# Running means by scans, inverse roots by ln and exp, own tokens' similarity from class projections, and an earlier third load

## The chip, the cores and the metric

The kernel runs on the 8 cores of one Trainium2 chip. Each core takes half of the queries of one of four sequences, and no core talks to another. The metric is the device time of the slowest core, in microseconds (us). Engines: PE is TensorE (matmul), PEld its weight loads, DVE is VectorE, ACT is ScalarE, POOL is GpSimd, SP issues DMAs.

## The reference

```python
x = L0_attn_x                                  # (4, 2048, 256)
xn = layernorm(x)
# attention 1, 16 heads of 16, causal; v = xn
y1 = (beta * softmax_causal(q1 k1) + alpha * I - gamma * running_mean) @ v     # q1, k1 from W_attn
# attention 2: each token has a class, and attends to keys of its own class
q, k, v = xn @ W_qkv
sim = mean over heads of (qg/|qg|) . (q/|q|)   # per token, qg is g_info[0, 0]
sim = (sim - sim.min()) / (sim.max() - sim.min()); pos = sim > 0.9   # over all four sequences
y2 = masked_attention(q, k, v, pos)            # 5 register tokens see both classes
out = x + y1 + y2 @ W_proj + b_proj
```

## The kernel before

**First part (`prepare`, lines 214 to 505).** Each core loads its own 2048 tokens (`xn`, 16 tiles of 128) and all tokens of the chip transposed (`x_t`, 16 blocks of 512; blocks 0 to 3 are its own). For the similarity it needs, per block, queries (projections by centred weights `w_c`, two jobs m = 0, 1 of 128 channels), their squares (ScalarE), the norms (a product of the squares with `head_ones`) and the dots with `qg`. Four blocks share one PSUM tile of norms and one of dots. Blocks 0 to 7 are done here, 8 to 15 in the second part. Meanwhile VectorE normalises `xn` (line 477), TensorE turns it (32 transposes, line 358), and ScalarE copies the turned tokens to `xn_t`. The running mean of every second tile (8 tiles, `OWN`) is made by 22 products of 256 columns (lines 368 to 372) on `xn` and on sums that GpSimd adds up (`acc`, lines 419 to 426); VectorE adds it to `base` (line 502). The inverse root of the norms is a ScalarE square root (line 394), a VectorE reciprocal (line 191) and one Newton step of four operations (`refine_rsqrt`); the last product gives the similarity term (line 193). A barrier of all engines ends the part.

**Second part (`attend`).** Projections of keys and queries, for the causal attention (CAUSAL) and for the class attention (CLASS), are split into three bf16 parts (high, mid, low: 24 "splits"), stored to DRAM by SP and loaded back as operands `ops_kt`, `ops_qt` in groups of four heads, in three buffers. The first six splits go by ScalarE, VectorE, ScalarE, GpSimd; the other 18 go from the bank by two ScalarE casts, and GpSimd subtracts twice. `JOBS` fixes the order of projection jobs: splits, similarity jobs ("x"), values ("v"), the mean over heads. Each job is two halves of one matmul call, and a bank of PSUM (`att_score`) is given free by ScalarE.

Attention goes over 8 groups (4 causal, 4 class) of two units of 512 queries. Each unit first needs the row maxima: "items", pairs of score products (line 1285) into three slots of PSUM, read by VectorE (line 1582), 832 products in all. When a unit's maxima are in, its softmax runs: score products (line 1353), exp on ScalarE (line 1498), products with the values (line 1387).

**The order.** `attend_plan` searches, at build time, one order of all events by a table of costs (`EVENT_COST` and the figures in `Pace`); each engine runs its events in that order. The plan places items between the jobs of the second part, and the events "dots", "norms", "terms" (the second inverse root), "edges" to "query_classes" (VectorE's work on the classes), "fill" and "load" behind the jobs named in `after`. An engine waits by semaphores, in program order.

## Time and profile before

| | us |
|---|---|
| runs | 756.21, 758.81, 830.32; median 758.81 |
| profiled execution | 749.93 |
| its span, slowest core (7) | 747.8, granted clock 0.998 |
| core 5 | 747.6, granted clock 1.000 |
| PE busy | 715.9 (96%) |
| DVE busy | 607.0 (81%) |
| ACT busy | 476.8 (64%) |
| POOL busy | 86.8 (12%) |

The profiled execution is 2.1 us longer than the span of its slowest core. Matmuls are pipelined and their ends are modelled, so that rows of PE overlap a little; the start of the next row tells when an operation was really over. A row of PE counts the passes: an f32 product shows as two rows, a transpose or a bf16 product as one. In the rows below `att_slot`, `att_score` and `att_o_ps` are PSUM tiles; `prob` also holds `xn`, `xn_t` and the split parts before the softmax uses it.

### The profile page before, as it was taken

What the parts mean: (1) busy time and instruction counts of PE and PEld (TensorE: products, weight loads), DVE (VectorE), ACT (ScalarE), POOL (GpSimd) and SP (SyncE); (2) the same over time, 40 slices, a digit from 0 to 9 for tenths busy, and PEclk for the clock granted to TensorE, in tenths of its full rate; (3) what the DMA queues carried; (4) which work ended last, traced back from release to release, by engine and by line L of the source; (5) the groups of instructions that cost most, each with busy time, mean ns of one, the idle gap of its engine ahead of it and who ended that gap; (6) DMA issues with size and microseconds to landing.
All of it is one profiled execution on the core that took longest, in us unless ns stands there. A gap on an engine that the chain in (4) does not pass through costs nothing.

```text
span 747.8 us, 15475 instructions; the slowest of 8 cores (742.8 to 747.8 us)
## 1 busy us (share of the span) xinstructions
PE 715.9 (96%) x6400; PEld 248.4 (33%) x6400; DVE 607.0 (81%) x1136; ACT 476.8 (64%) x609; POOL 86.8 (12%) x85
## 2 busy tenths in 40 slices
PE   6999999899899999999999999999999999999997
PEld 3365433344324334333332232222322232222333
DVE  3863078788989999999999999999999999999022
ACT  2363323454787677676767767767777767778873
POOL 4252105586000000000000000000000000000000
PEclk9999999999999999999999999999999999999999
DMA  8865876445702404206007000320000000000001
GB/s 200 273 213 107 174 127 113 107 118 148 145 2 43 87 1 90 47 2 135 2 1 134 2 2 1 71 64 1 2 2 2 1 1 3 2 1 1 3 22 35
DMA packets 26653, 46.47 MB, mean 62 GB/s; under 512 B 6008, under 2 KB 16768, under 8 KB 26456
## 3 DMA queue, kind: packets, MB, share of 16 engines
q1 hardware_dynamic: 26072, 43.92, 25.6%
q0 software_dynamic: 512, 1.57, 1.4%
q8 instruction: 50, 0.82, 0.5%
q14 instruction: 19, 0.16, 0.1%
HBM read 32.48 MB, written 10.51 MB: 57 GB/s over the span
## 4 chain that ended last, share of the span: by engine, by line
PE 76%; DVE 11%; ACT 3%; issue 1%; ACTq 0%; DVEq 0%
PE att_o_ps L1387 23%; PE att_score L1353 20%; PE att_slot L1285 15%; DVE att_part_max L1582 8%; PE att_score L618 4%; PE att_score L635 4%; ACT prob L1498 3%; PE att_score L612 2%; PE att_slot L1446 1%; PE att_slot L1436 1%; PE att_score L1338 1%; PE att_o_ps L1381 1%; PE att_slot L1295 1%; PE att_o_ps L172 0%; PE att_score L184 0%
## 5 line engine op out<-in xcount | busy, mean ns | idle before, releaser
L1582 DVE TENSOR_REDUCE att_part_max<-att_slot 128x1 f32<-128x512 f32 (+1 forms) x832 | 504.3, 662 | 50.7 <-PE att_slot L1295 25.6
L1498 ACT ACTIVATE prob<-att_score 128x1024 f32<-128x1024 f32 (+1 forms) x452 | 395.5, 929 | 145.4 <-PE att_score L1353 118.3
L1353 PE MATMUL att_score<-ops_qt,ops_kt 60*128 60x512 bf16 (+7 forms) x1792 | 221.5, 355 | 2.9 <-ACT prob L1498 1.0
L1285 PE MATMUL att_slot<-ops_kt,ops_qt 58*128 58x512 bf16 (+1 forms) x832 | 158.3, 377 | 14.9 <-DVE att_part_max L1582 14.0
L1387 PE MATMUL att_o_ps<-prob,v_f 128*17 128x512 f32 x1024 | 135.0, 598 | 0.0
L1285 PEld LDWEIGHTS att_slot<-ops_kt,ops_qt 58*128 58x128 bf16 x832 | 39.9, 93 | 223.8 <-DVE att_part_max L1582 215.7
L1353 PEld LDWEIGHTS att_score<-ops_qt,ops_kt 60*128 60x128 bf16 (+1 forms) x1792 | 76.4, 95 | 91.3 <-ACT prob L1498 37.8
L1387 PE MATMUL att_o_ps<-prob,v_a 128*17 128x512 f32 (+3 forms) x768 | 80.6, 491 | 0.0
L342 PE MATMUL cls_bank<-ops_kt,w_p 128*128 128x512 f32 x64 | 30.3, 628 | 2.5 <-DMA ops_kt<-in_x_t 1.6
L618 PE MATMUL att_score<-ops_kt,w_p 128*128 128x512 f32 x64 | 31.4, 616 | 0.0
L690 POOL TENSOR_TENSOR prob<-prob 128x512 bf16<-128x512 f32 x24 | 28.2, 1176 | 22.3 <-ACT prob L685 22.3
L1387 PEld LDWEIGHTS att_o_ps<-prob,v_f 128*17 128x17 f32 x1024 | 17.3, 95 | 36.2 <-issue 34.2
L1550 POOL TENSOR_TENSOR base<-base,att_y_sb 128x256 f32<-128x256 f32 x8 | 5.8, 730 | 188.4 <-DVE att_y_sb L1699 188.4
L1476 ACT ACTIVATE ops_qt<-att_score 128x512 f32<-128x512 f32 x16 | 9.6, 597 | 24.1 <-PE att_score L618 24.0
L635 PE MATMUL att_score<-prob,w_f 128*128 128x512 f32 x48 | 24.5, 623 | 0.0
L676 POOL TENSOR_TENSOR prob<-spl_whole,prob 128x512 f32<-128x512 f32 x18 | 22.2, 1232 | 16.6 <-ACT prob L667 15.8
L635 PE MATMUL att_score<-prob,w_a 128*128 128x512 f32 x48 | 21.9, 602 | 1.2 <-PEq L228 1.2
L665 ACT COPY spl_whole<-att_score 128x512 f32<-128x512 f32 x18 | 10.5, 586 | 17.2 <-PE att_score L635 16.7
L1698 DVE RECIPROCAL att_inv<-att_slot 128x16 f32<-128x16 f32 (+1 forms) x20 | 4.7, 233 | 18.4 <-PE att_slot L1446 16.4
L685 ACT CAST prob<-prob 128x512 bf16<-128x512 f32 x24 | 15.0, 625 | 6.7 <-DVE prob L656 5.0
L342 PEld LDWEIGHTS cls_bank<-ops_kt,w_p 128*128 128x128 f32 x64 | 12.5, 200 | 20.2 <-issue 15.9
L1387 PEld LDWEIGHTS att_o_ps<-prob,v_a 128*17 128x17 f32 x768 | 12.8, 95 | 18.4 <-issue 14.2
(161 smaller groups left out, 434.1 us busy)
## 6 DMA issues: line engine op xcount, KB each, us to landing
ops_kt<-in_x_t SPq DMA_DIRECT2D x16, 512.0 KB, 12.1
k_parts<-prob SPq DMA_DIRECT2D x32, 192.0 KB, 2.8
ops_kt<-k_parts SPq DMA_DIRECT2D x16, 384.0 KB, 7.7
ops_kt<-k_parts SPq DMA_DIRECT2D x16, 256.0 KB
q_parts<-prob SPq DMA_DIRECT2D x16, 192.0 KB, 2.8
ops_qt<-q_parts SPq DMA_DIRECT2D x16, 192.0 KB, 8.5
prob<-in_x_own SPq DMA_DIRECT2D x1, 2048.0 KB, 17.2
ops_kt<-k_parts SPq DMA_DIRECT2D x16, 128.0 KB
```

The source lines that it names most:

```text
L342: mm = nc.tensor.matmul(out[:, :], w_c[:, k, m * P:(m + 1) * P], xb[blk][:, k, :], start=(k == 0), stop=(k == KC - 1))
L612: mm = nc.tensor.matmul(out[:, t * C:(t + 1) * C], xn_t[:, k, at:at + P], const["w_f"][:, k, 2 * C:3 * C], start=(k == 0), stop=(k == KC - 1))
L618: mm = nc.tensor.matmul(out, similar["w_c"][:, k, m * P:(m + 1) * P], similar["xb"][blk][:, k, :], start=(k == 0), stop=(k == KC - 1))
L635: mm = nc.tensor.matmul(out, w[:, k, at:at + P], tokens, start=(k == 0), stop=(k == KC - 1))
L676: nc.gpsimd.tensor_tensor(spl["rest"][:, s % REST_RING, :], spl["whole"][:, x % WHOLE_RING, :], split_place(spl, s, 0), ALU.subtract).then ...
L685: nc.scalar.copy(split_place(spl, s, 1), spl["rest"][:, s % REST_RING, :]).then_inc(spl["mid_made"], 1)
L690: nc.gpsimd.tensor_tensor(split_place(spl, s, 2), spl["rest"][:, s % REST_RING, :], split_place(spl, s, 1), ALU.subtract).then_inc(spl["lo ...
L1285: mm = nc.tensor.matmul(slots[:, (k + par) % SLOTS, 0:w], qt[n % BUFS][rows, 2 * a, q0:q0 + P], kt[n % BUFS][rows, 2 * a, kb * QB:kb * QB ...
L1353: mm = nc.tensor.matmul(pair[:, par, lo:QB], kt[n % BUFS][rows, 2 * a + part, j * P:(j + 1) * P], qt[n % BUFS][rows, 2 * a + part, i * QB ...
L1387: mm = nc.tensor.matmul(o_ps[32 * h:32 * h + VW, lo:QB], v[:, j, h0 + h, :], prob[:, s % PRING, h, lo:QB], start=(j == 0), stop=(s in last ...
L1498: nc.scalar.activation(prob[:, s % PRING, heads, lo:QB], score[:, banks, lo:QB], ACT.Exp, scale=SCALE).then_inc(exp_done, 1)
L1582: nc.vector.tensor_reduce(maxima[:, par, a, t, kb:kb + 1], slots[:, (k + par) % SLOTS, 0:w], AX.X, ALU.max).then_inc(slot_used, 1)
```

## The change

1. **Running means.** The 22 products and GpSimd's sums go. TensorE sums each tile's predecessors with 32 products of 8 columns (`tiles_ahead`) on `xn`; VectorE scans each of the eight tiles along the tokens in the turned `xn_t`, starting from these sums (16 scans of 128 columns); TensorE turns the result back (16 transposes). The copies of the values into `v_a` go from ScalarE to GpSimd. The order of `prepare` is written anew: the projections of blocks 6 and 7 stand between the turns.
2. **Inverse roots.** Square root and reciprocal become Ln and Exp(-0.5 ..) on ScalarE, for the two inverse roots of norms. The first one moves to the start of the second part (`early_terms`). Norms and dots of the first part lie in the three slots, so that the first item waits for `early_terms`.
3. **Own tokens' similarity.** `x_t` holds only the other sequences (12 blocks, loaded by 12 DMAs of 512 KB instead of 16). Own tokens are blocks 12 to 15, from the normalised turned tokens: 12 and 13 are the tiles of the class queries, whose squares are taken from the splits' own banks, 14 and 15 the other tiles ("x" jobs on `xn_t`). The four splits of class queries move ahead, between those jobs.
4. **Third load.** The load of group 2 is issued in two halves, behind the third and sixth of the last splits, instead of behind the last value job but two.
5. Costs of the plan change, and with them the order that it finds.

```diff
+            for blk in range(6):
+                for m in range(KC):
+                    project(blk, m)
+                if blk == 3:
+                    pe.wait_ge(centred, 2)
+                    similarity_dots(nc, dots, similar, 0).then_inc(dots_done, 1)
+            pe.wait_ge(shapes_in, 16)
+            pe.wait_ge(xn_made, 1)
+            for k in range(KC):
+                for t in range(TILES):
+                    at = (2 * OWN + 1) * (t % 2) + OWN - t // 2
+                    mm = nc.tensor.matmul(begin_sums[:, k * OWN:(k + 1) * OWN], xn[:, t, k * P:(k + 1) * P],
+                                          shape_const(const, "tiles_ahead")[:, at:at + OWN],
+                                          start=(t == 0), stop=(t == TILES - 1))
+            mm.then_inc(begin_made, 1)
+            turn(0)
+            norms_of(0)
+            turn(1)
+            project(6, 0)
...
+                for c in range(KC):
+                    ins_ = nc.vector.tensor_tensor_scan(running[:, p, c * P:(c + 1) * P],
+                                                        xn_t[:, c, 2 * p * P:(2 * p + 1) * P],
+                                                        zero[:, :].broadcast_to([P, P]),
+                                                        begins[:, c, p:p + 1], ALU.add, ALU.add)
+                ins_.then_inc(running_made, 1)
...
+def first_inverse_root(nc, act, sem, root, norms):
+    nc.scalar.activation(root, norms, ACT.Ln).then_inc(sem, 1)
+    act.wait_ge(sem, 1)
+    nc.scalar.activation(root, root, ACT.Exp, scale=-0.5).then_inc(sem, 1)
...
 def similarity_terms(dve, chain, term, root, root_t, norms, dots):
-    chain.link(dve.reciprocal(root, root))
     refine_rsqrt(dve, chain, root, norms, root_t)
...
+def own_tokens(xn_t, j, k):
+    return xn_t[:, k, :].rearrange("p (a two t) -> p a two t", two=2, t=P)[:, 4 * (j % 2):4 * (j % 2) + 4, j // 2, :]
...
+def queries_of_class(job):
+    return job[0] == "q" and job[1] == CLASS
+FIRST = len(splits_of(CAUSAL)) // KC
+SPLITS = (splits_of(CAUSAL)[:FIRST] + [job for job in splits_of(CLASS) if queries_of_class(job)]
+          + splits_of(CAUSAL)[FIRST:] + [job for job in splits_of(CLASS) if not queries_of_class(job)])
...
+JOBS = (SPLITS[:FIRST] + similarity_jobs(range(4 * EARLY_FOURS, OTHERS)) + VALUE_JOBS[:1]
+        + alternating(SPLITS[FIRST:SECOND], similarity_jobs(BLOCKS_OF_KEYS)) + VALUE_JOBS[1:2]
+        + SPLITS[SECOND:CAUSAL_SPLITS] + [("mean",)] + VALUE_JOBS[2:3] + SPLITS[CAUSAL_SPLITS:][:3] + VALUE_JOBS[3:4]
+        + SPLITS[CAUSAL_SPLITS:][3:6] + VALUE_JOBS[4:5] + SPLITS[CAUSAL_SPLITS:][6:] + VALUE_JOBS[5:])
...
     nc.scalar.copy(spl["whole"][:, x % WHOLE_RING, :], bank).then_inc(spl["whole_made"], 1)
+    if square is not None:
+        nc.scalar.activation(square, bank, ACT.Square).then_inc(squared, 1)
...
-             SPLITS[CAUSAL_SPLITS + 5]: [("query_classes",)], SPLITS[-1]: [], ("v", 5): [("flush",), ("load", 2, "kq")]}
+             SPLITS[CAUSAL_SPLITS + 5]: [("query_classes",)], ("v", 5): [("flush",)]}
+    for at, which in ((2, "k"), (5, "q")):
+        after.setdefault(SPLITS[CAUSAL_SPLITS + at], []).append(("load", 2, which))
```

TensorE in the first part, before, from the first norms on (`cls_norms`, `cls_dots` and `cls_bank` are PSUM tiles; `prob` holds the tokens):

```order
L184 MATMUL cls_norms<-ops_kt,shapes 32x512 x8
L342 MATMUL cls_bank<-ops_kt,w_p 128x512 x8
L172 MATMUL cls_dots<-ops_kt,sim_w_dot 32x512 x8
L184 MATMUL cls_norms<-ops_qt,shapes 32x512 x8
L358 MATMUL cls_bank<-shapes,prob 128x128 x32
L368 MATMUL cls_bank<-prob,shapes 128x256
L369 MATMUL cls_bank<-prob,shapes 128x256
L372 MATMUL cls_bank<-ops_qt,ones 128x256
```

Behind them more rows of the means like the last three follow. The same place in the changed kernel:

```order
L385 MATMUL slots<-shapes,prob 128x8 x32
L361 MATMUL cls_bank<-shapes,prob 128x128 x8
L190 MATMUL slots<-ops_kt,shapes 32x512 x8
L361 MATMUL cls_bank<-shapes,prob 128x128 x8
L353 MATMUL cls_bank<-ops_kt,w_p 128x512 x2
L361 MATMUL cls_bank<-shapes,prob 128x128 x8
L353 MATMUL cls_bank<-ops_kt,w_p 128x512 x2
L361 MATMUL cls_bank<-shapes,prob 128x128 x8
L353 MATMUL cls_bank<-ops_kt,w_p 128x512 x4
L179 MATMUL slots<-ops_kt,sim_w_dot 32x512 x8
L371 MATMUL cls_bank<-shapes,cls_running 128x128 x8
L190 MATMUL slots<-ops_qt,shapes 32x512 x8
```

The tile sums stand where the first norms stood, ahead of the first turn, and the means are replaced by two times eight transposes, one of them behind the last norms.

ScalarE at the start of the second part, before (the branch ends the barrier):

```order
L1450 UNCONDITIONAL_BRANCH
L649 CAST prob<-att_score 128x512
L685 CAST prob<-prob 128x512
L649 CAST prob<-att_score 128x512
L685 CAST prob<-prob 128x512
```

And in the changed kernel:

```order
L1512 UNCONDITIONAL_BRANCH
L197 ACT_TABLE_LOAD
L197 ACTIVATE sim_term<-slots 128x512
L199 ACT_TABLE_LOAD
L199 ACTIVATE sim_term<-sim_term 128x512
L702 CAST prob<-att_score 128x512
L740 CAST prob<-prob 128x512
```

Two table loads and two activations now stand ahead of the first split; the same four stand where the second square root stood, behind the second value job. The table load ahead of the first softmax exp is gone.

TensorE behind the last similarity norms, before (`att_slot` are the slots of the items, `att_score` the banks of the jobs):

```order
L184 MATMUL att_score<-ops_qt,shapes 32x512 x8
L1285 MATMUL att_slot<-ops_kt,ops_qt 128x512 x2
L635 MATMUL att_score<-prob,w_a 128x512 x9
L1285 MATMUL att_slot<-ops_kt,ops_qt 128x512 x2
L635 MATMUL att_score<-prob,w_a 128x512
L1285 MATMUL att_slot<-ops_kt,ops_qt 128x512 x2
```

And in the changed kernel:

```order
L190 MATMUL att_score<-ops_qt,shapes 32x512 x8
L1347 MATMUL slots<-ops_kt,ops_qt 128x512 x2
L1357 MATMUL slots<-ident_halves,mask_exp 128x64 x4
L688 MATMUL att_score<-prob,w_a 128x512 x5
L1347 MATMUL slots<-ops_kt,ops_qt 128x512 x2
L688 MATMUL att_score<-prob,w_a 128x512
L1347 MATMUL slots<-ops_kt,ops_qt 128x512 x2
```

Five halves of projections stand there now where nine stood. In the whole of TensorE's order 102 score products of items stand ahead of the first softmax product before, 90 now, and from behind the turn of the second unit's result on (the second `L1446`, `L1508` now) the two orders are the same.

## Rows read from the trace of the kernel before

**Rows 1.** Busy by stretches: start:end, length, busy us by engine, granted clock, DMA.

```profile
47.07:50.78 3.71, 3.71 (x37) 3.71 (x34) 2.87 (x1) 3.57 (x8) 1.77 (x3) 1.00 0.79 194
94.87:245.42 150.55, 143.12 (x1056) 55.46 (x1055) 130.16 (x243) 81.99 (x127) 49.68 (x49) 0.99 0.48 100
121.50:141.80 20.30, 17.37 (x56) 5.69 (x52) 17.31 (x23) 9.73 (x18) 15.28 (x15) 0.92 0.70 161
187.97:245.42 57.45, 55.55 (x669) 20.31 (x667) 52.44 (x107) 43.58 (x58) 1.79 (x3) 1.00 0.38 66
245.42:747.80 502.38, 486.77 (x5036) 151.68 (x5034) 435.58 (x797) 359.74 (x416) 5.09 (x7) 1.00 0.13 26
300.00:430.00 130.00, 125.53 (x1284) 40.02 (x1276) 125.23 (x227) 93.02 (x119) 2.91 (x4) 1.00 0.23 45
```

**Rows 2.** In order of time, first part: start us, us, engine, line, operation, count.

```profile
31.18 5.26 DVE L477 TENSOR_SCALAR prob<-prob,cls_mv,cls_rstd 128x256 f32<-128x256 f32 x16 [0.32 <-DVE cls_rstd L159]
...
34.58 1.92 PE L184 MATMUL cls_norms<-ops_kt,shapes 128*32 128x512 f32 x16
...
47.07 3.48 PEld L358 LDWEIGHTS cls_bank<-shapes,prob 128*128 128x128 f32 x32 [0.84 <-issue]
47.07 3.71 PE L358 MATMUL cls_bank<-shapes,prob 128*128 128x128 f32 x32
...
54.53 0.87 DVE L502 SCALAR_TENSOR_TENSOR base<-cls_bank,cls_share,base 128x256 f32<-128x256 f32 x2
...
60.12 0.59 PE L372 MATMUL cls_bank<-ops_qt,ones 128*128 128x256 f32 x2
```

**Rows 3.** The chain that ended last: start us, us, engine, tile, line, count.

```profile
435.40 1.69 PE att_score L1338 x64
```

**Rows 4.** Groups by line and shape, 94 to 188 us: busy us, mean ns, idle before.

```profile
L676 POOL TENSOR_TENSOR prob<-spl_whole,prob 128x512 f32<-128x512 f32 x18 | 22.2, 1232 | 16.6 <-ACT prob L667 15.8
L1285 PE MATMUL att_slot<-ops_kt,ops_qt 58*128 58x512 bf16 x78 | 15.4, 392 | 5.5 <-DVE att_part_max L1582 5.5
...
L635 PEld LDWEIGHTS att_score<-prob,w_f 128*128 128x128 f32 x48 | 8.0, 189 | 6.6 <-issue 6.3
```

**Rows 5.** In order of time, start of the second part.

```profile
61.95 10.54 PE L635 MATMUL att_score<-prob,w_a 128*128 128x512 f32 x24 [1.24 <-PEq L228]
...
63.94 0.59 ACT L649 CAST prob<-att_score 128x512 bf16<-128x512 f32 x1 [7.31 <-PE att_score L635]
...
72.62 0.59 ACT L649 CAST prob<-att_score 128x512 bf16<-128x512 f32 x1 [0.81 <-DMA k_parts<-prob]
```

**Rows 6.** In order of time, second inverse root, and the table load before the softmax.

```profile
119.62 1.92 PE L184 MATMUL att_score<-ops_qt,shapes 128*32 128x512 f32 x16
...
123.11 3.34 DVE L191 RECIPROCAL att_y_sb<-att_y_sb 128x512 f32<-128x512 f32 x1
...
130.94 0.48 DVE L1612 MEMSET att_o_ps<- 128x512 f32 x1 [0.18 <-DVE sim_term L193]
...
187.59 1.28 ACT L1498 ACT_TABLE_LOAD   x1
```

**Rows 7.** In order of time, maxima on VectorE, 256 and 512 columns wide.

```profile
95.25 0.76 DVE L1582 TENSOR_REDUCE att_part_max<-att_slot 128x1 f32<-128x256 f32 x2 [19.38 <-PE att_slot L1295]
...
131.33 7.18 DVE L1582 TENSOR_REDUCE att_part_max<-att_slot 128x1 f32<-128x512 f32 x12
```

**Rows 8.** Third load in time; group loads' landing (by line); stores (the page's issues).

```profile
188.89 2.50 SPq L519 DMA_DIRECT2D ops_kt<-k_parts  x4
...
DMA to landing us min/median/max: 5.2/9.0/17.0
...
k_parts<-prob SPq DMA_DIRECT2D x32, 192.0 KB, 2.8
```

**Rows 9.** The clock: stretch as in rows 1, and in order of time.

```profile
138.00:138.50 0.50, 0.50 (x6) 0.22 (x6) 0.50 (x1) 0.50 (x1) 0.35 (x1) 0.50 0.67 164
...
138.62 3.26 PE L624 MATMUL att_score<-sim_term,shapes 128*16 128x512 f32 x4
```

273 lines of the change are left out of this document (147 added, 126 removed).

## The prediction

> **What bounds the kernel now.** After the page's head (its busy shares stand in the table above) I read the busy time by stretches, then the first 250 us in order of time, then single groups. From 245 us on TensorE is busy 486.77 of 502.38 us, and from 300 to 430 us VectorE 125.23 of 130.00 [rows 1]: both are full there, and the row maxima (VectorE) feed the scores (TensorE). Before 245 us VectorE has room: from its first maximum at 94.87 to 245.42 it works 130.16 of 150.55 us, TensorE 143.12 [rows 1]. So TensorE's work sets the time of the first 245 us, with VectorE close behind at the end of them.
>
> The order of instructions on TensorE is the same in both kernels from the row at 245.42 us on (row 317 of the order before, 294 of the order after); VectorE's too, from the unit maxima just ahead of it. So the last 502.4 us stay, and the forecast is the change in the time at which that row is reached.
>
> **Part 1, the first part of the kernel.** TensorE comes to the first norms at 34.58 us [rows 2]. Behind them stood projections, dots, norms and 32 transposes, these to 47.07 + 3.71 = 50.78, and the 22 products of the running means to 60.12 + 0.59 = 60.71, 9.9 us. The means go. What comes:
> - A wait. The tile sums read normalised tokens, which VectorE finishes at 31.18 + 5.26 = 36.44 us [rows 2]. Before, norms and projections stood in this gap; now TensorE has nothing ready: 36.44 - 34.58 = +1.9 us. The whole rest of the part stands behind the wait, so all of it counts.
> - 32 products of eight columns, each with 128x128 f32 weights of its own. An f32 product is two rows in the trace (24 rows for 12 calls in [rows 5]), so 64 weight loads with almost nothing to stream. No row shows such a product. From below: 64 bf16 products of 16 columns took 1.69 us [rows 3], so 1.7 us. From above: a single f32 load shows 189 ns [rows 4], 64 of them 12.1 us. The nearest are the transposes, the same tokens as weights back to back: 32 loads in 3.48 us [rows 2], 109 ns each, 64 of them 7.0 us. I take 7.0.
> - 16 transposes of the running sums at 3.71/32 = 0.116 us: +1.9 us.
>
> Sum: 1.9 + 7.0 + 1.9 - 9.9 = +0.9 us, with bounds -4.4 and +6.0 by the tile sums alone. The part ends as before, with one pair of base updates behind TensorE's last product.
>
> Hidden there are the 16 scans on VectorE. No row shows a scan. Below stands the base update, two of 256 columns in 0.87 us [rows 2], some 0.2 us for 128; above the reciprocal, 512 columns in 3.34 us [rows 6], 0.84 us for 128. They start as ScalarE copies each block of turned tokens, and TensorE has some 7 us of projections, dots and norms between the last turn and the last running transposes. At 0.2 they cost nothing; at 0.84 the last four end 3.4 us after the last copy, and with the small operations behind them they push the base updates out by up to 2.7 us. I take 0, being nearer to the update. The 16 value copies move from ScalarE to GpSimd: at 1.2 us, its price for a 512-column subtraction [rows 4], they would end near 36.5 + 19 = 56, still before 61. The reciprocal that leaves VectorE here was hidden behind the means.
>
> **Part 2, ScalarE at the start of the second part.** Before, its first cast starts at 63.94, 1.99 us after the part begins at 61.95 [rows 5]. Now a table load, Ln, a table load and Exp stand ahead of it: 2 x 1.28 by the one table load shown [rows 6], and 2 x 0.59 by the cast of the same size [rows 5], 3.7 us. The casts start 1.8 us later. The fifth cast waited 0.81 us for a store [rows 5], which the delay covers, so 1.0 us stays. Queued behind it are the six splits, and so the banks that the next projections need and the first loads of operands. I take +1.0 (bounds 0 and 1.8). The Trainium skill, "ScalarE: Activation LUTs", section "Table sets: the hidden batching unit", says that one set holds both functions, so that Ln and then Exp need one load; the order shows a load ahead of each, so this program doesn't get that. By the page's rule the sum would be up to 1.3 us less here.
>
> **Part 3, four projections less.** Own tokens' blocks now take two of their four blocks from the class queries' splits. Four jobs go, 16 rows of TensorE at 10.54/24 = 0.44 us [rows 5]: -7.0 us. ScalarE squares as many blocks as before: 0.
>
> **Part 4, the second inverse root.** Before [rows 6], norms end at 119.62 + 1.92 = 121.54; after square root, reciprocal, four steps, product and clearing VectorE is free at 130.94 + 0.48 = 131.42, 9.9 us later. Now Ln 0.6, table load 1.28 and Exp 0.6 (the load for Ln can pass ahead of its wait), then the rest as before, from the reciprocal's end at 123.11 + 3.34 = 126.45 to 131.42, 5.0 us: 7.5 us. VectorE is back 2.4 us earlier. TensorE lost 20.30 - 17.37 = 2.9 us between 121.5 and 141.8 [rows 1], waiting for slots. But it now has five halves of projections to lay behind the norms where it had nine (order), so it comes to the next score products 4 x 2 x 0.44 = 3.5 us earlier. I take 0 for its stall (bounds -2.9 and +2). The earlier third load gains nothing: it was issued at 188.89 and such loads landed within 17 us [rows 8], near 206; its operands are first read by the 161st of the 832 score products, the 59th of the 84 between 187.97 and 245.42, so near 228, and no wait of TensorE for a load stands in the trace.
>
> **Part 5, twelve maxima moved.** Ahead of the first softmax product, at 187.97, TensorE had placed 102 score products, now 90; both stand at 186 at the common row. Of the twelve, eight are 512 and four 256 wide. On TensorE they take up to 12 x 15.4/78 = 2.4 us [rows 4], 2.0 with the narrower ones: less before 187.97, more behind. On VectorE 8 x 7.18/12 + 4 x 0.76/2 = 6.3 us [rows 7] come behind, where it worked 52.44 of 57.45 us [rows 1]. The fullest long stretch is 125.23/130.00 = 96.3%; by that this one becomes (52.44 + 6.3)/0.963 = 61.0 us, +3.5. From below it is TensorE's 2.0, from above VectorE's present share of 91.3%: 64.3, +6.9. I take +3.5, net +1.5: a part of what part 3 saves is given back here.
>
> **Sum.** +0.9 + 1.0 - 7.0 + 0 + 1.5 = -3.6 us: span 747.8 - 3.6 = 744.2, profiled execution 749.93 - 3.6 = 746.3. The runs shown have a median of 758.81, 9 us over the profiled execution; I put the same difference on the median: 755.2. Core 7's fall of the clock [rows 9] isn't counted as a gain: core 5 had a clock of 1.000 and took 747.6 us.
>
> **Rivals.**
> - *The forecast, a small gain*: chance 0.5, 755.2, own range 752 to 758.
> - *A larger gain.* The tile sums stream at the bf16 products' 1.7 us, and VectorE keeps up behind the first softmax: -3.6 - 5.3 - 1.5 = -10.4, 748.4. For it: no row shows f32 loads with little to stream. Against it: 109 ns per load in the transposes. 0.2.
> - *Slower: the clock falls at the tile sums.* There TensorE waits 1.9 us, and then streams 8 columns per load for 7 us. On core 7 the granted clock stood at 0.50, the 1.2 GHz level, from 138.0 us for some 3 us, after a stretch in which TensorE was often idle; four rows took 3.26 instead of 4 x 0.44 us [rows 9]. If it falls early in the sums, they last up to twice as long (+7.0), and the transposes and norms behind them lose some 1.5 us as there: -3.6 + 8.5 = +4.9, 763.7. It decides once more than 3.6 us are lost. Against it: in the transposes the granted clock stayed 1.00 [rows 1]. The Trainium skill, "TensorE: Matmul & The Clock Gate", Part 4, says that transposes don't count as busy for the clock, by which it could fall in the turned blocks as well and give this rival's time; 3.71 us of transposes at 1.00 don't bear that out. 0.17.
> - *The earlier load delays the class stores.* Its loads go ahead of stores on the same queue; group loads landed after 5.2 to 17.0 us, stores after 2.8 [rows 8], and the split ring holds four. ScalarE would wait for a store, TensorE for a bank: up to +4, so 759, no gain. Against it: GpSimd's two subtractions of 1.2 us per split [rows 4] spread four splits over some 10 us anyway. 0.1.
>
> The rest, 0.03, is for causes not seen.
>
> **Range and chances.** 746.0 to 762.5 leaves out the far ends of the second and third case. Faster by over 2% (about what a measurement of this kernel can tell from no change) means below 743.6: only with every bound on the good side, 0.03. Slower by over 2% means above 774: 0.02. Within 2%: 0.95.
>
> **What would show it.** The tile sums as 64 rows in 7 us at a granted clock of 1.00, with 1.9 us of idle TensorE ahead of them; the second part beginning at 62 to 64 us; the first cast 3.7 us after that; the first softmax product near 187.97 + 0.9 + 1.0 - 7.0 - 2.0 = 180.9; VectorE some 96% busy from there to the common row, near 241.8. The forecast is wrong if the second part begins before 59 or after 66, if the common row is reached before 237, or if the work behind it takes another time than 502.4 us.

## The result, and the profile after

The changed kernel takes 769.98 us (median of four, 768.84 to 792.31), 1.0157 times the kernel before, 95% interval 1.0103 to 1.0212: slower by 1.6%, and the interval leaves open whether it is over 2%. The forecast was 755.2, with a range of 746.0 to 762.5. The profiled execution took 768.84 us.

In many executions of either kernel some pairs of cores are held at a granted clock of 0.81 for up to 160 us and take some 22 us longer (here cores 0 to 5, for 15 to 61 us), so spans are compared below on the undisturbed cores, those with a mean clock of 0.966 or more (0.995 or more for the kernel before).

The spans and clocks of the slowest and the fastest core after, and the line of the clock in 40 slices from the page:

```profile
core 3: 767.0 us, clock 0.963
...
core 7: 751.7 us, clock 0.990
...
PEclk9869899688999999999999999999999999999999
```

Before, the clock was 1.000 on seven cores and 0.998 on the eighth. Now every core loses clock, most of it in the first 30% of the span; behind that four cores fall once for some 3 us. Core 7 of the changed kernel is undisturbed and shows the stages plainly. Its busy time by stretches (columns as in [rows 1]): the tile sums; from the last norms to the first softmax product; from there to the second turn of results (the common row); the rest:

```profile
33.78:44.24 10.46, 10.46 (x65) 10.46 (x66) 2.52 (x2) 0.24 (x1) 7.51 (x16) 0.68 0.52 193
123.22:183.79 60.57, 52.38 (x226) 23.04 (x225) 52.22 (x87) 30.61 (x54) 37.28 (x34) 1.00 0.70 164
183.79:247.67 63.88, 59.40 (x696) 21.28 (x694) 58.54 (x118) 42.96 (x57) 1.77 (x3) 0.97 0.18 32
247.67:751.70 504.03, 486.62 (x5036) 151.54 (x5034) 436.17 (x797) 359.95 (x416) 5.11 (x7) 1.00 0.13 25
```

The sums ran at a mean clock of 0.68. They fall into two stretches (core 7, columns as above):

```profile
33.78:37.45 3.67, 3.67 (x33) 3.67 (x34) 2.52 (x2) 0.24 (x1) 3.67 (x5) 1.00 0.94 338
37.45:44.09 6.64, 6.64 (x34) 6.64 (x33) 0.00 (x0) 0.00 (x0) 3.84 (x12) 0.50 0.29 118
```

In the first 3.67 us 33 rows begin, one every 0.11 us. Then the clock goes from 1.00 to 0.50, the 1.2 GHz level, and the other 31 rows take 6.64 us, 0.21 us each (the three that are still running at the cut count in both lines). The rows of core 7 in order of time that answer to [rows 2], [rows 5] and [rows 6]:

```profile
33.78 10.46 PE L385 MATMUL slots<-shapes,prob 128*128 128x8 f32 x64 [0.39 <-DVE prob L507]
...
45.96 2.75 PE L190 MATMUL slots<-ops_kt,shapes 128*32 128x512 f32 x16
46.79 1.61 DVE L527 TENSOR_TENSOR_SCAN cls_running<-prob,cls_begins,cls_zero 128x128 f32<-128x128 f32 x4 [2.34 <-ACT prob L421]
...
65.70 6.68 PE L688 MATMUL att_score<-prob,w_a 128*128 128x512 f32 x15 [1.58 <-PEq L240]
...
69.40 0.57 ACT L702 CAST prob<-att_score 128x512 bf16<-128x512 f32 x1
...
129.23 1.09 DVE L159 TENSOR_SCALAR att_y_t<-att_y_t 128x512 f32<-128x512 f32 x1
...
132.79 0.48 DVE L1688 MEMSET att_o_ps<- 128x512 f32 x1 [0.18 <-DVE sim_term L205]
...
133.87 0.39 PE L1347 MATMUL slots<-ops_kt,ops_qt 58*128 58x512 bf16 x2 [2.47 <-DVE att_part_max L1653]
```

The second part begins at 65.70 instead of 61.95, and behind the second inverse root TensorE waits 2.47 us instead of 0.85. On core 3 the same wait is followed by a fall of the clock; the next projection takes 2.07 us instead of the 1.12 of core 7, and the stretch below has a mean clock of 0.57:

```profile
140.66 0.61 PE L1347 MATMUL slots<-ops_kt,ops_qt 58*128 58x512 bf16 x2 [2.47 <-DVE att_part_max L1653]
141.20 2.07 PE L688 MATMUL att_score<-prob,w_a 128*128 128x512 f32 x2
...
137.06:157.29 20.23, 15.68 (x38) 3.99 (x37) 13.67 (x22) 5.39 (x11) 9.39 (x9) 0.57 0.50 128
```

Six of eight cores fall to 0.50 there, for 3 to 17 us, and seven for some 3 to 7 us behind the first softmax product.

### The profile page after: what moved, and what is told of

Same layout as the page of the kernel before. It is cut to its first block, busy times and chain, and to the rows that moved or that the text cites. A ratio compares the mean times of both kernels' runs of the same rounds, so it can differ in the third digit from the quotient of the medians.

```text
span 767.0 us, 15517 instructions; the slowest of 8 cores (751.7 to 767.0 us)
## 1 busy us (share of the span) xinstructions
PE 729.8 (95%) x6418; PEld 255.6 (33%) x6418; DVE 609.7 (79%) x1152; ACT 476.7 (62%) x598; POOL 82.4 (11%) x88
## 4 chain that ended last, share of the span: by engine, by line
PE 75%; DVE 11%; ACT 3%; issue 2%; ACTq 0%
PE att_o_ps L1449 22%; PE att_score L1415 20%; PE slots L1347 15%; DVE att_part_max L1653 9%; PE att_score L688 6%; PE att_score L671 3%; ACT prob L1569 2%; PE att_score L664 2%; PE slots L1508 1%; PE slots L1498 1%; PE att_score L1400 1%; PE att_o_ps L1443 1%; PE att_o_ps L179 1%; PE slots L1357 1%; PE att_score L190 0%
## 5 line engine op out<-in xcount | busy, mean ns | idle before, releaser
L1653 DVE TENSOR_REDUCE att_part_max<-slots 128x1 f32<-128x512 f32 (+1 forms) x832 | 504.2, 663 | 58.0 <-PE slots L1347 27.2
L1347 PE MATMUL slots<-ops_kt,ops_qt 58*128 58x512 bf16 (+1 forms) x832 | 160.3, 382 | 22.1 <-DVE att_part_max L1653 20.9
L1347 PEld LDWEIGHTS slots<-ops_kt,ops_qt 58*128 58x128 bf16 x832 | 40.0, 93 | 234.8 <-DVE att_part_max L1653 226.9
L353 PE MATMUL cls_bank<-ops_kt,w_p 128*128 128x512 f32 x64 | 32.5, 664 | 0.9 <-DVE w_p L467 0.9
L688 PE MATMUL att_score<-prob,w_a 128*128 128x512 f32 x48 | 28.6, 729 | 1.6 <-PEq L240 1.6
L1774 DVE RECIPROCAL att_inv<-slots 128x16 f32<-128x16 f32 (+1 forms) x20 | 4.7, 234 | 18.4 <-PE slots L1508 17.0
L664 PE MATMUL att_score<-w_f,prob 128*128 128x256 f32 x64 | 17.6, 407 | 0.0
L671 PE MATMUL att_score<-ops_kt,w_p 128*128 128x512 f32 x32 | 17.0, 699 | 0.0
```

Of the source, the lines that this page charges most:

```text
L353: mm = nc.tensor.matmul(out[:, :], w_c[:, k, m * P:(m + 1) * P], xb[blk][:, k, :], start=(k == 0), stop=(k == KC - 1))
L664: mm = nc.tensor.matmul(out[:, t * C:(t + 1) * C], xn_t[:, k, at:at + P], const["w_f"][:, k, 2 * C:3 * C], start=(k == 0), stop=(k == KC - 1))
L671: mm = nc.tensor.matmul(out, similar["w_c"][:, k, m * P:(m + 1) * P], tokens, start=(k == 0), stop=(k == KC - 1))
L688: mm = nc.tensor.matmul(out, w[:, k, at:at + P], tokens, start=(k == 0), stop=(k == KC - 1))
L1347: mm = nc.tensor.matmul(slots[:, (k + par) % SLOTS, 0:w], qt[n % BUFS][rows, 2 * a, q0:q0 + P], kt[n % BUFS][rows, 2 * a, kb * QB:kb * QB ...
L1653: nc.vector.tensor_reduce(maxima[:, par, a, t, kb:kb + 1], slots[:, (k + par) % SLOTS, 0:w], AX.X, ALU.max).then_inc(slot_used, 1)
```

## The experiments

The table takes the starts of TensorE's rows in each profiled execution, on the undisturbed cores: when the second part begins, then us to the last norms, to the first softmax product, to the second turn (the common row), to the end. One number is a median, two are lowest and highest. The last columns are the median span of such cores over all executions of the run, and their number; in the profile of vecsum there are only two.

| kernel | 2nd part | norms | softmax | 2nd turn | rest | median span | cores |
|---|---|---|---|---|---|---|---|
| before | 61.6 | 57.7 | 66.7 | 57.4 | 502.6 | 746.0 to 746.8 | 160, four jobs |
| changed (again) | 68.1 | 57.5 | 60.1, 67.1 | 62.8, 64.7 | 505.1 | 758.4 | 19 |
| beforesums | 74.1 | 57.4 | 66.7 | 57.4 | 504.0 | 759.2 | 30 |
| wide | 61.0 | 57.5 | 60.3, 67.0 | 62.8, 64.7 | 505.4 | 754.2 | 28 |
| vecsum | 58.0 | 59.1 | 63.0, 64.2 | 64.7, 65.5 | 507.3 | 749.8 | 8 |
| sqrt2 | 68.2 | 57.5 | 64.5, 69.7 | 63.1, 64.7 | 505.0 | 760.5 | 20 |
| told | 66.9 | 58.5 | 56.7, 59.0 | 65.6, 70.0 | 503.8 | 755.9 | 32 |
| costs | 67.2 | 57.5 | 67.6, 74.1 | 61.9, 65.4 | 502.2 | 760.8 | 26 |
| twice | 61.7 | 57.5 | 64.9, 65.6 | 63.9, 65.0 | 503.1 | 752.8 | 36 |
| nonewton | 62.3 | 57.5 | 58.0, 60.2 | 62.8, 65.0 | 505.5 | 747.5 | 34 |
| lateload | 67.8 | 58.5 | 56.9, 63.8 | 69.0, 70.4 | 504.6 | 761.5 | 26 |

**again**: the changed kernel once more.

> The changed kernel itself, to set it beside the kernel before core by core. In the first look four cores of one die had a granted clock of 0.81 for some 36 us of the first 185, and the kernel before showed such pairs of cores too in later runs (0.96 on average over the whole run, 20 us longer). Theory 1 (the change costs by its own falls to 0.50): on cores without the 0.81 level the second part begins at 65 to 70 us instead of 59 to 62, and their spans are 751 to 764 us, beside 745 to 749 for the kernel before on such cores. Rival (the loss is the 0.81 level alone, which comes and goes with the chip): cores without it take 743 to 747, as forecast, and both kernels lose alike where it comes.

The rival falls: on undisturbed cores the change still costs 758.4 - 746.8 = 11.6 us, 1.6%. By the medians of six cores the second part begins 6.5 us late, 3.1 come back ahead of the first softmax product, 6.2 are lost behind it, and 2.5 in the rest. Whole executions, disturbed cores and all, gave 1.0431 (1.0386 to 1.0476).

The fall at the sums doesn't begin at one row: in this run and the one above it comes from 0.6 to 5.1 us behind their first row, and on core 7 of this run ahead of it, after a longer wait for the tokens:

```profile
36.10:36.40 0.30, 0.00 (x0) 0.01 (x1) 0.26 (x2) 0.00 (x0) 0.06 (x1) 0.50 0.69 266
...
36.42 13.79 PE L385 MATMUL slots<-shapes,prob 128*128 128x8 f32 x64 [2.77 <-DVE prob L507]
```

So the wait could be the cause and not the sums; the next two runs part them.

**beforesums**: the kernel before with the tile sums put in as dead work.

```diff
...
             pe.wait_ge(xn_made, 1)
+            for k in range(KC):
+                for t in range(TILES):
+                    nc.tensor.matmul(idle[:, k * OWN:(k + 1) * OWN], xn[:, t, k * P:(k + 1) * P],
+                                     ident[:, 0:OWN], start=(t == 0), stop=(t == TILES - 1))
             for tb in range(KBLOCKS):
```

> The kernel before with nothing changed but the 32 products of eight columns put in ahead of the turned blocks, their result not used. Theory 1 (streaming eight columns per 128x128 weights lets the clock fall): on every core the granted clock falls to 0.50 about 4 us into the 64 rows; they take 10 to 12 us, the 32 transposes behind them lose 2 to 3 us, the second part begins 13 to 15 us later, at 72 to 77 us, and the spans of cores without the 0.81 level are 758 to 762 us (before: 747). Rival (the fall comes from another part of the change): 64 rows in 5 to 7 us at a clock of 1.00, the second part at 66 to 69, spans of 752 to 754.

In order of time, core 7:

```profile
45.99 11.18 PE L357 MATMUL cls_idle<-shapes,prob 128*128 128x8 f32 x64
57.02 6.39 PE L363 MATMUL cls_bank<-shapes,prob 128*128 128x128 f32 x32
...
74.58 3.67 PE L640 MATMUL att_score<-prob,w_a 128*128 128x512 f32 x8 [1.23 <-PEq L228]
```

Theory 1 holds: the clock falls to 0.50 in the sums on all eight cores, the transposes behind take 6.39 instead of 3.71 us [rows 2], the second part begins 12.5 us later, and the stages as far as the second turn are as before. The ratio is 1.0175 (1.0150 to 1.0199). In this kernel TensorE has no wait ahead of the sums on any core, and the clock falls 2.2 to 4.6 us into them: the fall needs no wait.

**wide**: the same sums with long streams.

```diff
-            for k in range(KC):
-                for t in range(TILES):
-                    at = (2 * OWN + 1) * (t % 2) + OWN - t // 2
-                    mm = nc.tensor.matmul(begin_sums[:, k * OWN:(k + 1) * OWN], xn[:, t, k * P:(k + 1) * P],
-                                          shape_const(const, "tiles_ahead")[:, at:at + OWN],
-                                          start=(t == 0), stop=(t == TILES - 1))
+            for t in range(TILES):
+                at = (2 * OWN + 1) * (t % 2) + OWN - t // 2
+                mm = nc.tensor.matmul(slots[0:OWN, 2, 0:C], shape_const(const, "tiles_ahead")[:, at:at + OWN],
+                                      xn[:, t, :], start=(t == 0), stop=(t == TILES - 1))
...
```

> The changed kernel with one edit: the tile sums as 16 products that stream 256 columns of tokens past weights of 8 columns (32 rows on TensorE), in place of 32 products that stream 8 columns past weights of 128 columns (64 rows); the result of 8 rows is copied by VectorE and turned by two small transposes behind the first turned block. In the changed kernel the granted clock fell to 0.50 some 4 us into the sums on all eight cores; the sums took 11.5 us and the turns and norms behind them lost another 2.7 us on the slowest core. Theory 1 (the clock falls because of what TensorE does in the sums): with long streams it stays up; 32 rows at 0.27 us (as the 256-column value products show) take some 8 to 9 us, the turn and the norms go back to 0.93 and 1.9 us, the second part begins near 63 us on core 3 instead of 69.2, and the time is some 5 us less, 765. Rival (the clock falls at this place whatever streams, because of the load of work before it or of the pause): 0.50 again from 37 to 39 us on, 32 rows take up to 15 us, the second part begins at 69 or later, and the time is 770 or above.

The 8 rows of sums are then copied by VectorE and turned by two small transposes. In order of time, core 6, whose clock stays at 1.00 to 186 us:

```profile
33.66 7.07 PE L386 MATMUL slots<-prob,shapes 128*8 128x256 f32 x32 [0.50 <-DVE prob L512]
...
41.90 1.92 PE L190 MATMUL slots<-ops_kt,shapes 128*32 128x512 f32 x16
...
60.81 3.67 PE L695 MATMUL att_score<-prob,w_a 128*128 128x512 f32 x8 [1.58 <-PEq L240]
```

The same tokens are summed in 7.07 us, the norms are back at 1.92, and the second part begins at 61. At a clock of 1.00 that is no quicker than the short rows (64 x 0.11 = 7.1 us); what is gained is the clock. Five cores keep 1.00 in the sums; the three with the longest wait ahead of them, 2.2 to 2.3 us, fall within their first us for 3.4 us and come back while the sums run, where every core of the changed kernel stays at 0.50 for 10 to 17 us. So a fall can begin with the wait; but the short rows bring one without it (beforesums), and they alone keep the clock down. The changed kernel's 758.4 becomes 754.2.

**vecsum**: the sums go to VectorE, on the turned tokens; the 32 products go.

```diff
+                        ins_ = nc.vector.tensor_reduce(sums[:, k, 2 * p:2 * p + 4],
+                                                       xn_t[:, k, 2 * p * P:(2 * p + 4) * P].rearrange(
+                                                           "p (a t) -> p a t", t=P), AX.X, ALU.add)
...
```

> The changed kernel with the tile sums taken off TensorE: VectorE sums each tile along the turned tokens (8 reductions of 512 columns, some 0.65 us each as the maxima show, and 16 small operations), nothing else is moved. Theory 1 (the sums and the fall of the clock that they bring cost 11.5 + 2.7 us): the granted clock stays up between 34 and 52 us, the second part begins near 55 to 57 us, and the time is 770 - 12 to 14, so 756 to 758, if nothing behind gives it back. Rival a (the 128-column f32 transposes pull the clock down too): the clock falls to 0.50 at the turns, and the second part begins after 60. Rival b (VectorE becomes the bound of the first part: 16 scans at 0.40 us, 8 reductions, 16 small operations): TensorE waits ahead of the last running transposes, and the second part begins at 58 to 61.

In order of time, core 7, the end of the first part:

```profile
53.38 1.37 PE L373 MATMUL cls_bank<-shapes,cls_running 128*128 128x128 f32 x8
54.98 3.22 DVE L550 SCALAR_TENSOR_TENSOR base<-cls_bank,cls_share,base 128x256 f32<-128x256 f32 x8
58.53 3.75 PE L695 MATMUL att_score<-prob,w_a 128*128 128x512 f32 x4 [3.78 <-PEq L240]
```

Rival b holds in a smaller size: VectorE reaches the base updates late, TensorE waits 3.78 instead of 1.58 us at the barrier, and the clock falls there for 6.8 us. The second part still begins 3.7 us earlier than before. Rival a falls: on the two undisturbed cores the clock is 1.00 in the turned blocks.

**sqrt2** (second inverse root back to square root and reciprocal, order kept) and **told** (the plan told of the table loads).

```diff
-                    first_inverse_root(nc, act, rooted, root, norms)
+                    nc.scalar.activation(root, norms, ACT.Sqrt).then_inc(rooted, 1)
...
+                    chain.link(nc.vector.reciprocal(root, root))
```

```diff
-            pace.on_vector(pace.on_scalar(pace.tensor + DRAIN, 1.2), 3.4)
+            pace.on_vector(pace.on_scalar(pace.tensor + DRAIN, 2.8), 5.0)
...
-    paces = [Pace(scalar=2.5)]
+    paces = [Pace(scalar=3.8)]
```

> The changed kernel with only the second inverse root put back to a square root on ScalarE and a reciprocal on VectorE, in the changed order (five halves of projections behind the norms). In the changed kernel VectorE is back 8.1 us after the norms end, TensorE waits 2.5 us for it there, and on six of eight cores the clock falls to 0.50 at that place, for 3 to 18 us. Theory 2 (the short cover is the cause, not Ln and Exp): the reciprocal of 3.3 us takes the place of a table load and an Exp, 1.9 us, so that VectorE is back 1.4 us later, TensorE waits 3.9 us, and the clock falls on as many cores or more; the time is 1.4 to 5 us longer, 771 to 775. Rival (the table loads of Ln and Exp are the cause of the wait): the wait falls back to 0.9 us as before the change, the falls at this place go, and the time is 3 to 8 us less, 762 to 767.

> The changed kernel, but the plan is told of the table loads that the trace shows: Ln and Exp of the second inverse root 2.8 us on ScalarE instead of 1.2 and 5.0 us on VectorE instead of 3.4, ScalarE free at 3.8 us of the second part instead of 2.5. The order then lays eight halves of projections behind the norms, not five. Theory 2: 3 x 0.86 = 2.6 us more work lies under VectorE's absence of 8.1 us, so that TensorE's wait of 2.5 us goes, and with it the fall of the clock to 0.50 at this place on the cores that show it; the slow cores gain 3 to 10 us there, and the time is 762 to 768. The tile sums' fall stays. Rival (the clock falls for another reason, such as a lowered level on the die): the falls near 140 us stay on as many cores though the wait is gone, and the time is 768 to 772.

sqrt2, core 3, in order of time:

```profile
128.94 3.34 DVE L1684 RECIPROCAL att_y_sb<-att_y_sb 128x512 f32<-128x512 f32 x1
...
138.55 0.61 PE L1347 MATMUL slots<-ops_kt,ops_qt 58*128 58x512 bf16 x2 [4.99 <-DVE att_part_max L1653]
139.08 2.07 PE L688 MATMUL att_score<-prob,w_a 128*128 128x512 f32 x2
```

told, core 5:

```profile
126.21 7.13 PE L688 MATMUL att_score<-prob,w_a 128*128 128x512 f32 x16
133.28 0.39 PE L1347 MATMUL slots<-ops_kt,ops_qt 58*128 58x512 bf16 x2
```

Theory 2 holds: with the reciprocal the wait is 4.99 us, and all six undisturbed cores fall; with eight halves laid under VectorE's absence the wait is gone, three of six cores don't fall at all ahead of the softmax and the others for 3.4 us, 19 us behind the norms and not 10 as in the changed kernel. So the wait is a matter of the order, and Ln and Exp are no worse than the reciprocal. told reaches the first softmax product in 56.7 to 59.0 us from the norms, with 86 score products ahead of it instead of 90, but the second turn in no less than 65.6 from there: 755.9.

**costs**: the plan's class costs as before the change; 102 score products stand ahead of the first softmax product again (and 192 ahead of the common row, not 186).

```diff
-EVENT_COST = {"early_terms": 3.4, "edges": 2.0, "ends": 2.9, "classes": 2.8, "key_classes": 4.2, "query_classes": 3.3}
+EVENT_COST = {"early_terms": 3.4, "edges": 2.4, "ends": 1.7, "classes": 1.9, "key_classes": 2.1, "query_classes": 1.4}
```

> The changed kernel with the plan's old costs for VectorE's work on the classes (2.4, 1.7, 1.9, 2.1, 1.4 us instead of 2.0, 2.9, 2.8, 4.2, 3.3). The order then has 102 score products of items ahead of the first softmax product, as before the change, not 90; everything ahead of the fourth last third of the projections is as in the changed kernel. Theory 3 (the twelve maxima moved behind the first softmax product cost what VectorE needs for them, 6.3 us at a busy share of 92%): the first softmax product comes 2 to 4 us later, the second turn of results is reached some 3 us earlier than in the changed kernel, and the falls of the clock to 0.50 behind the first softmax product become fewer; undisturbed cores take 747 to 757 us. Rival (VectorE is full there as well, so that it doesn't matter on which side the maxima stand): the first softmax product comes 6 to 7 us later, and the spans are those of the changed kernel.

Stretches of core 4, norms to first softmax product and on to the second turn:

```profile
125.00:199.00 74.00, 63.54 (x253) 25.34 (x251) 58.66 (x98) 30.52 (x54) 36.99 (x34) 0.86 0.64 142
199.00:261.00 62.00, 57.61 (x679) 20.92 (x677) 55.83 (x113) 42.74 (x57) 1.76 (x2) 1.00 0.16 27
```

Theory 3 fails: the maxima put back cost as much ahead of the softmax as they cost behind it. On core 4 the clock's mean is 0.86 there; core 3, which falls for 3.4 us alone, still takes 67.6 us to the first softmax product, 7 more than the changed kernel without a fall. 760.8, no gain. With the wide sums too it is no better:

> The wide tile sums (16 products that stream 256 columns) and the plan's old class costs together. With the wide sums alone the second part began at 60.5 to 61.7 us on cores without the 0.81 level, the first softmax product came at 178.6 to 184.0, the second turn was reached 64 us later, and their spans were 748 to 757 us. If theories 1 and 3 hold and add: the second part at 61, the first softmax product near 182, the second turn 58 to 61 us later; spans of undisturbed cores 744 to 750 us, at or a little below those of the kernel before (745 to 749). Rival (VectorE decides from the first maximum on, so that the 6 us saved ahead of it are lost at the second turn in any order): spans of 748 to 754.

755.7 us (22 cores), against 754.2 for the wide sums alone. With the plan told as well it was 749.6 (ten cores), nearer:

> As the wide sums with the old class costs, and the plan is also told of the table loads of the second inverse root (2.8 us on ScalarE, 5.0 on VectorE). Eight halves of projections then stand behind the norms, and 96 score products ahead of the first softmax product. Theory 2 (the wait behind the norms makes the clock fall near 135 us): the wait of 2.5 us goes, no core without the 0.81 level falls to 0.50 between 120 and 160 us, and the spans of such cores are 742 to 748 us. Rival: the falls move to another place, and the spans are no better than with the old class costs alone, 746 to 752.

**twice**: the wide sums, and 7 us of dead projections behind the norms, into banks that the next call overwrites.

```diff
...
                     if kind == "begin":
+                        if JOBS[x] in SPLITS[SECOND:SECOND + 4]:
+                            for half in range(2):
+                                nc.tensor.matmul(score[:, JOB_BANKS[x], :], const["w_a"][:, half, 0:P],
+                                                 xn_t[:, half, 0:QB], start=True, stop=True)
```

> The wide sums, and behind the last similarity norms TensorE does 16 rows more of 512 columns (7.0 us at 0.44 us a row), whose result is not used: as many as the change had taken away with four projections. From the last norms to the second turn of results the kernel before took 124.2 us and the changed one 124.0 on cores where the clock didn't fall there, though TensorE was busy 117.8 us of it before and 110.5 now; VectorE 110.1 and 110.8. Theory V (VectorE, with the latency of three slots, sets this stretch, so that what the four projections saved on TensorE became idle TensorE): the 7 us more cost nothing, the stretch stays at 124 to 126 us, the wait of 2.5 us behind the norms and the fall to 0.50 that follows it go, and the spans of cores without the 0.81 level are 746 to 752 us, not above the wide sums' median of 754. Rival T (TensorE's work sets it, as the prediction had it): the stretch becomes 131 us, and the spans are 755 to 761.

Core 2 of it, then core 4 of the changed kernel run again, then core 5 of the kernel before; the two stretches as above:

```profile
117.20:182.80 65.60, 59.15 (x242) 26.04 (x241) 51.67 (x86) 30.54 (x54) 36.76 (x34) 1.00 0.67 156
182.80:247.20 64.40, 59.44 (x696) 21.36 (x694) 58.39 (x118) 42.89 (x57) 1.76 (x2) 0.97 0.16 30
```

```profile
122.90:183.70 60.80, 52.41 (x227) 23.06 (x227) 52.43 (x87) 30.54 (x54) 37.27 (x34) 1.00 0.71 163
183.70:246.90 63.20, 58.06 (x697) 21.18 (x695) 58.37 (x118) 42.95 (x57) 1.78 (x3) 1.00 0.18 35
```

```profile
120.27:186.99 66.72, 62.22 (x268) 26.25 (x264) 57.61 (x97) 33.97 (x63) 44.83 (x40) 1.00 0.57 135
186.99:244.44 57.45, 55.54 (x669) 20.30 (x667) 52.44 (x107) 43.60 (x58) 1.79 (x3) 1.00 0.38 69
```

Theory V falls for the first stretch and T comes near: 7.0 us more on TensorE make it some 4.5 us longer than in wide's cores without a fall (60.3 to 60.9). No undisturbed core falls near 140 us any more. The span is 752.8 all the same, no more than wide's 754.2; by the table it is the last stretch that is shorter, 503.1 instead of 505.4 (more on this stretch below). In the second stretch VectorE's share of the time is what it was: 58.4 us of work in 63.2, 92%, after 52.44 in 57.45, 91%, before. told (60.48 of 65.64 on core 5) and costs (55.83 of 62.00) have 92 and 90%: the stretch follows VectorE's work through four orders, though no run changes that work alone.

**nonewton**: the wide sums, and the second inverse root without Newton's four operations.

```diff
-                    similarity_terms(nc.vector, chain, similar["term"][:, 1, :], root, root_t, norms, dots)\
+                    nc.vector.tensor_tensor(similar["term"][:, 1, :], root, dots, ALU.mult)\
```

> The wide sums, and the second inverse root without its Newton step: four operations of VectorE go, 0.69 + 0.69 + 1.09 + 1.53 = 4.0 us, so the similarity terms of half of the blocks are those of Ln and Exp alone. Theory V: VectorE is back about 4.1 us after the norms end instead of 8.1, TensorE doesn't wait there, the clock doesn't fall near 140 us, and the stretch from the norms to the second turn is 4 us shorter, 120 to 121 us; spans of undisturbed cores 743 to 749. Rival T: only the wait of 2.5 us behind the norms goes, and the stretch is 121.5 to 124 us.

747.5 us. Seven of eight cores don't fall ahead of the first softmax product. From the norms to the second turn the eight cores take 121.2 to 124.6 us, median 122.9, within T's range; the two that fall nowhere in it take 121.2 and 121.4, instead of the 122.9 to 124.0 of three such cores of the changed kernel. That lies between T and V. The gain is in the first stretch, near the wait of 2.5 us that is gone; the second is as long as ever (62.8 to 65.0).

**lateload**: the third load at its old place. The order changes with it (86 products ahead of the softmax, as in told).

```diff
...
-             SPLITS[CAUSAL_SPLITS + 5]: [("query_classes",)], ("v", 5): [("flush",)]}
-    for at, which in ((2, "k"), (5, "q")):
-        after.setdefault(SPLITS[CAUSAL_SPLITS + at], []).append(("load", 2, which))
+             SPLITS[CAUSAL_SPLITS + 5]: [("query_classes",)], ("v", 5): [("flush",), ("load", 2, "kq")]}
```

> The changed kernel with the third load back at its old place, behind the last value job but two. The prediction counts the earlier load as nothing: undisturbed cores as in the changed kernel, 752 to 766 us with a median near 758, the stretch behind the first softmax product 63 to 65 us, no wait of TensorE for a load. Rival (the earlier loads delay the stores of the class splits): 1 to 4 us less than the changed kernel.

Neither guess: it is slower. In order of time, core 7:

```profile
184.17 2.50 SPq L560 DMA_DIRECT2D ops_kt<-k_parts  x4
...
190.46 2.62 SPq L1245 DMA_DIRECT2D ops_qt<-att_turned  x4
...
201.17 0.28 DVE L1743 CAST att_turned<-slots 32x128 bf16<-32x128 f32 x1 [4.97 <-DMA ops_qt<-att_turned]
...
201.84 0.61 PE L1345 MATMUL slots<-ops_kt,ops_qt 58*128 58x512 bf16 x2 [4.88 <-DVE att_part_max L1651]
```

The small transfer of the maxima from `att_turned` is issued behind the late load (issued from 184 to 190 us), ends late, and VectorE can't write its buffer again for 5 us. With told, where the load goes early, VectorE has no such wait. So with this order, which brings the first softmax product early, the earlier load is worth some 4 us (69.0 to 70.4 to the second turn, beside told's 65.6 on four of six cores). The late load with the changed kernel's own order wasn't run.

Three last runs put the cures together: **widelast** (wide and told), **widelean** (wide, no Newton step, plan told), **veclean** (the same with vecsum's sums).

> The wide sums and the plan told of the table loads (2.8 us on ScalarE, 5.0 on VectorE, ScalarE free at 3.8 us), the changed costs of the classes kept; nothing is left out of the computation. If the sums' fall and the wait behind the norms are the two causes and add: second part at 61 us (as with the wide sums), 58.5 us to the norms, 57 to 59 to the first softmax product (as when told), 65.6 to the second turn, 504 behind it: spans of cores without the 0.81 level 746 to 749 us, 10 us under the changed kernel's median of 758 and level with the kernel before. If VectorE keeps more back, 750 to 755.

> The wide sums, the second inverse root without its Newton step (as in nonewton, the similarity terms of half of the blocks are those of Ln and Exp alone), and a plan that knows both: 2.8 us on ScalarE, 1.3 on VectorE there. nonewton had spans of 742.5 to 753.5, median 747.5, with 57.5 us to the norms, 58 to 60 to the first softmax product and 63 to 65 to the second turn. If what is left is a matter of order: the stretch from the norms to the second turn 119 to 121 us, spans 743 to 746, at or below the kernel before (746 to 747). If not: 746 to 749.

> As widelean, but with the tile sums on VectorE (eight reductions and 16 small operations) instead of the wide products on TensorE. With that alone the second part began at 57.4 to 58.5 us, 3 us ahead of the wide sums, but 59 us passed to the norms instead of 57.5, with short falls of the clock at the end of the first part. If the first part's gain holds: second part at 57.5 to 58.5, spans 741 to 745, below the kernel before by 2 to 5 us. Rival (the other sequences' blocks land no earlier, so that the second part waits for them): spans as widelean's, within 1 us.

Median spans: 752.9 (19 cores), 747.9 (26) and 743.8 (8), beside 746.0 for the kernel before. widelast misses its 746 to 749: the wait is gone, but the second turn still comes 65.6 to 68.7 us behind the softmax. veclean, which leaves out the second Newton step, is the one version whose undisturbed cores lie below the kernel before, by 2 us on eight cores; whole executions took 771.64 us at best, so a faster version isn't shown.

## Why the prediction was wrong

The forecast by stretches, beside the medians of the undisturbed cores (again, less before), in us:

| stretch | forecast | measured |
|---|---|---|
| start of the second part | +0.9 | +6.5 |
| to the last norms | +1.0 | -0.1 |
| to the first softmax product (-7.0, 0 and -2.0) | -9.0 | -3.1 |
| to the common row | +3.5 | +6.2 |
| behind it | 0 | +2.5 |

*Part 1, the tile sums at 7.0 us: the step that failed first.* The price was right at the clock that it assumed: at 1.00 the rows come every 0.11 us, as the transposes' 109 ns, and 64 would be 7.1 us. But the clock doesn't stay: from the first row to the next operation the sums take 9.2 to 13.6 us, and turns and norms behind them lose some 2 more. This is the prediction's own rival "Slower: the clock falls at the tile sums", given 0.17 because the transposes had kept their clock [rows 1]. They were the right neighbour for the price, but not for the clock: they stream 128 columns for each weight load, the sums 8. beforesums and wide show it from both sides. Of the 1.9 us of idle TensorE ahead of the sums, 0.39 were left on core 7 above, where VectorE was done earlier; in the run again it was 0.3 to 2.8. The scans (0.40 us each) and the value copies (7.60 us for 16) were hidden, as said.

*Part 2, +1.0: the delay came, its cost didn't.* The first cast starts 3.70 us into the second part, as worked out. Yet the norms come 57.5 us later as before (57.7), and TensorE is busy 57.0 of them: it had other jobs and banks enough. The trace has a table load of 1.28 us ahead of Ln and another ahead of Exp. The Trainium skill, "ScalarE: Activation LUTs", section "Table sets: the hidden batching unit", has one set hold both functions, so that one load would do; the trace, with its two loads, doesn't agree, and no run here shows what one load less would give.

*Part 3, -7.0: the work went, its time came back in part.* From the norms to the first softmax product TensorE's work fell from 62.22 to 52.41 us (the lines under twice), about the 9.0 forecast for the four projections and the twelve maxima. But the stretch fell only from 66.7 to 60.1 to 60.8 where the clock doesn't fall, since TensorE's idle time in it grew from 4.5 to 8.4; nearly all of that are waits for VectorE's maxima, 1.6 us of the growth behind the norms. With falls the stretch took 66.5 to 67.1. Putting 7.0 us of work back (twice) cost some 4.5. The premise that TensorE's work alone sets the time of the first 245 us failed here.

*Part 4, stall taken as 0: failed.* Its own figures, TensorE 3.5 us earlier and VectorE only 2.4, already gave +1.1. VectorE was back 8.1 us after the norms, not 7.5 (one operation took 1.09 instead of 0.55 us), while five halves cover only 4.4; the bound of +2 was the right end, and TensorE waits 1.6 us longer. What it had no term for: this wait is followed by a fall to 0.50 on some cores, and without the wait (told) the fall at this place is gone. In the run again three of six undisturbed cores fell, for 17 us, and lost about 6 us. The early load was counted as nothing; lateload shows it worth some 4 us in another order.

*Part 5, twelve maxima: the mechanism supported, the size off.* VectorE's work behind the first softmax product grew by 5.9 us, near the 6.3 worked out, but its share there is 92%, not the 96.3% taken from 300 to 430 us. The stretch's own share, 91.3%, which was the far bound, gives 64.3; 62.8 to 63.2 were measured without a fall. Forecast +3.5, measured +5.6, and 1 to 2 more with falls. Moving the maxima back (costs) gains nothing.

*The last 502.4 us* took 503.7 to 505.4 in the run again; the prediction had no term there. One pause of TensorE is new (core 6 of the first run):

```profile
628.10 0.38 PE L1508 MATMUL slots<-shapes,att_o_sb 128*128 128x128 f32 x2 [1.16 <-issue]
```

The profile shows nothing that it waits for. beforesums, whose order behind the sums is the old one, has such a pause too, at 711 to 717 us, and the kernel before has none over 1 us, so such a pause comes without the new order as well; its cause stays open. The rest goes with falls of 3.4 us, at the pause or near the end: in the two runs of the changed kernel the five undisturbed cores without one take 503.3 to 504.6 us here, the eight with one 505.0 to 505.7. In twice no core pauses so, and the stretch is 503.1. Why one core falls behind the same wait and its neighbour doesn't stays open.

## What to carry to other kernels

Cost a short-stream product by its clock, not by its rows alone: weights reloaded for 8 columns brought TensorE to half speed here, and the dense work behind them paid too; try the short operand as the weights (wide), or the sum on another engine (vecsum). Work removed from one engine comes back as time only as far as the next wait allows: before booking it, take the share that the other engine reaches in that very stretch, not in the fullest one. When a planner's table sets the order, its entries are part of the change: 1.2 us for what the trace shows as 2.5 cost a wait and, on some cores, a fall of the clock.

## What was not expected of the hardware

A wait of 2.5 us behind projections at 0.44 us a row was followed by up to 17 us at 0.50 on one core and by none on another, in the same execution and order; 7 us of dead work there (twice) made the spans no longer. And at a clock of 1.00 a row of 8 columns took 0.11 us, as long as a transpose's row of 128: streaming less saved nothing, and 32 rows of 256 columns past small weights did the same sums in the same 7 us without the fall.
